# SyncE fetches one more column of an attention turn, a row at a time

**Profile.** One profiled execution on the slowest core, in us unless ns is written; L12 is line 12 of the kernel. 1 busy time (PEld: TensorE's weight loads), 2 busy tenths in 40 slices (PEclk: granted clock), 3 DMA queues, 4 the chain that ended last, 5 costly groups with the idle time before them and its releaser, 6 DMA issues. The chain is left out here.

```text
span 17237.5 us, 150545 instructions
## 1 busy us (share of the span) xinstructions
PE 5138.1 (30%) x46324; PEld 4704.4 (27%) x46324; DVE 7976.1 (46%) x9040; ACT 3632.0 (21%) x3618; POOL 12869.2 (75%) x13206
## 2 busy tenths in 40 slices
PE   1000000000233444444433444444442444444441
PEld 1000000000013434333432434343332434343431
DVE  2699888888873333333332333333331333333334
ACT  0122111111771111111111111111111211111111
POOL 5777777777777777777777777777777777777776
PEclk9999999999999767767765777777665777776775
DMA  9454444444763444444432444444441444444442
GB/s 304 126 157 153 146 146 145 143 144 146 274 228 102 126 120 125 121 121 122 126 109 78 126 120 126 120 126 121 121 122 48 144 121 126 121 126 121 126 120 75
DMA packets 785338, 2315.94 MB, mean 134 GB/s; under 512 B 271024, under 2 KB 296817, under 8 KB 784673
## 3 DMA queue, kind: packets, MB, share of 16 engines
q1 hardware_dynamic: 317072, 1544.98, 25.5%
q0 software_dynamic: 414240, 444.27, 15.0%
q10 hardware_dynamic: 54000, 326.42, 4.7%
HBM read 1406.91 MB, written 907.87 MB: 134 GB/s over the span
## 5 line engine op out<-in xcount | busy, mean ns | idle before, releaser
L534 POOL DMA_INDIRECT rows<-table,ring_ids x12050 | 11372.0, 944 | 3702.8 <-issue 3671.1
L903 PE MATMUL banks<-T,ein 128*128 128x198 bf16 x22050 | 2698.7, 299 | 6269.9 <-DVE rows L1314 6026.2
L903 PEld LDWEIGHTS banks<-T,ein 128*128 128x128 fp8e4 x22050 | 2475.6, 119 | 6493.1 <-issue 6361.1
L1317 DVE TENSOR_TENSOR logit<-rows,alpha_e 128x50 f32<-128x50 f32 x375 | 92.9, 248 | 6337.3 <-DMA rows<-table,ring_ids 6336.1
L1090 DVE TENSOR_TENSOR T<-banks,query 128x6272 fp8e4<-128x6272 f32 x300 | 1993.4, 6686 | 41.7 <-issue 41.7
L903 PE MATMUL banks<-T,z 128*128 128x198 bf16 x22050 | 1990.4, 248 | 19.4 <-DMA z<-hot 17.7
L794 ACT ACTIVATE banks<-exps 128x825 f32<-128x825 f32 x750 | 618.3, 857 | 6353.3 <-DVE exps L1335 6353.3
L903 PEld LDWEIGHTS banks<-T,z 128*128 128x128 fp8e4 x22050 | 1918.0, 97 | 29.4 <-issue 28.2
L1338 DVE TENSOR_TENSOR X<-rows,banks 128x1600 f32<-128x1600 f32 x375 | 1120.7, 2988 | 755.7 <-ACT X L797 749.6
L1342 DVE TENSOR_TENSOR_SCAN S<-banks,X 128x1716 f32<-128x1716 f32 x375 | 1399.3, 3732 | 28.4
L871 PE MATMUL banks<-stat,ones 128*128 128x128 f32 x2 | 0.8, 502 | 4199.5 <-DVEq L1122 4199.5
(11 more groups left out here) (249 smaller groups left out, 5563.7 us busy)
## 6 DMA issues: line engine op xcount, KB each, us to landing
ein<-hot SPq DMA_DIRECT2D x450, 784.0 KB
z<-hot SPq DMA_DIRECT2D x450, 784.0 KB
sums<-stage_rows ACTq DMA_DIRECT2D x375, 850.0 KB
hot<-T SPq DMA_DIRECT2D x300, 784.0 KB, 3.4
rows<-table,ring_ids POOLq DMA_INDIRECT x12050
conv_dst<-z SPq DMA_DIRECT2D x25, 4000.0 KB, 21.8
ein<-conv_dst SPq DMA_DIRECT2D x125, 800.0 KB, 6.2
msgs<-z SPq DMA_DIRECT2D x125, 800.0 KB, 3.9
```

Of the source, the lines that this page charges most:

```text
L534: return pool.indirect_dma_start(out=out_, out_offset=None, in_=table_, in_offset=at(col))
L903: last = nc.tensor.matmul(picked[n % 3].rearrange("p t r -> p (t r)"), hot_in[h][:, i, :], T3[:, h * HALF + i, :], start=(h + i == 0), sto ...
```

**Old kernel.**

| what | before |
|---|---|
| time, median of 3 runs (lowest to highest) | 17225.21 us (17223.0 to 17225.28) |
| profiled execution: its time, its span | 17239.24 us, 17237.5 us |
| busy share of the span: GpSimd, VectorE, TensorE, ScalarE | 75%, 46%, 30%, 21% |
| mean granted TensorE clock | 0.789 |
| attention turns, all layers | 75 |
| a TensorE column of the sample turn: first half, second half | 7.2 us, 4.4 us |
| VectorE in one slot, from the end of its wait for the gathers to the slot handed back | 11 us |
| SyncE, load issued to TensorE's first matmul on it | 4.8 us |

**Task.**

```python
def gat_layer(x, src, dst, Ws, Wd, a_s, a_d, b):
    xs = (x @ Ws).reshape(n, H, C)
    xd = (x @ Wd).reshape(n, H, C)
    al_s = jnp.einsum('nhc,hc->nh', xs, a_s)
    al_d = jnp.einsum('nhc,hc->nh', xd, a_d)
    e = leaky_relu(al_s[src] + al_d[dst], negative_slope=0.2)
    m = segment_max(e, dst, num_segments=n)
    ex = exp(e - m[dst])
    alpha = ex / segment_sum(ex, dst, num_segments=n)[dst]
    return segment_sum(xs[src] * alpha[:, :, None], dst, num_segments=n).reshape(n, H * C) + b
```

**Change tried.** GpSimd no longer gathers column 23 of slot 2. SyncE copies its 128 rows from `table`, each with a DMA of its own whose address comes from a register. The ids of that column are laid out once in a new DRAM tensor, and in each turn they are read into registers in eight groups of 16. Two groups are issued at the end of the turn before, once slot 2 has been handed back, and two more behind the loads for each of TensorE's first three columns. Before the loads for the fourth column SyncE waits until all 128 rows have landed and tells VectorE, which waits for that in slot 2.

```diff
+ROW_SLOT, ROW_COL, RG = 2, J - 2, 16
+        row_ids = dram("row_ids", (ITER, P), i32)
 @@ SyncE, ahead of the layout of TensorE's ids
+                sp.dma_start(row_ids.rearrange("i p -> p i"),
+                             src.rearrange("(p i b j) -> b j p i", i=ITER, b=SLOTS, j=J)[ROW_SLOT, ROW_COL]).then_inc(row_ids_turned, 16)
 @@ SyncE, gat_layer
+                def fetch_rows(it, first):
+
+                    _, nodes = nc.values_load_multi_w_load_instructions(
+                        row_ids[bass.ds(it, 1), first:first + RG], engines=(mybir.EngineType.SP,),
+                        min_val=0, max_val=N - 1, skip_runtime_bounds_check_because="ids of nodes lie in 0..N-1")
+                    for i, node in enumerate(nodes):
+                        sp.dma_start(slot_rows[first + i:first + i + 1, ROW_SLOT, ROW_COL, :],
+                                     table[bass.ds(node, 1), :]).then_inc(rows_landed, 16)
+
                 def turn(it, last):
                     for n in range(NPE):
+                        if n == 3:
+                            sp.wait_ge(rows_landed, 16 * P)
+                            sp.sem_clear(rows_landed)
+                            sp.sem_inc(rows_here, 1)
                         for h in range(2):
                             held(hot_free[h], (L * ITER + it) * NPE + n + 1)
                             sp.dma_start((ein, z)[h][:, 0:HB // 4],
...
                         if n == 3 and not last:
                             load_alphas(it + 1)
+                        if n < 3:
+                            for g in range(2 * n + 2, 2 * n + 4):
+                                fetch_rows(it, g * RG)
+                        if n == NPE - 1 and not last:
+                            start_rows(it + 1)
+
+                def start_rows(it):
+                    held(slot_ready, (L + 1) * CHUNKS + it * SLOTS + ROW_SLOT + 1)
+                    for g in range(2):
+                        fetch_rows(it, g * RG)
 
                 load_alphas(0)
+                start_rows(0)
 @@ SyncE, before the layers
+            sp.wait_ge(row_ids_turned, 16)
 @@ GpSimd, edge_turn
-                    for j in range(J - by_pe[b]):
+                    for j in range(J - by_pe[b] - (by_pe[b] > 0 and b == ROW_SLOT)):
 @@ VectorE, gat_pass
-                        dve.wait_ge(gat_gathered[b], (ONE_STEP - 16 * BY_PE[b]) * (L * ITER + it + 1))
+                        dve.wait_ge(gat_gathered[b], (ONE_STEP - 16 * (BY_PE[b] + (b == ROW_SLOT))) * (L * ITER + it + 1))
+                        if b == ROW_SLOT:
+                            dve.sem_inc(dve_turn, 1)
+                            dve.wait_ge(rows_here, L * ITER + it + 1)
```

More of the change, by code:

```diff
@@ L253, in build @@
         pe_taken = sem("pe_taken")
+        row_ids_turned, rows_landed, rows_here = sem("row_ids_turned"), sem("rows_landed"), sem("rows_here")
         split_loaded = [sem(f"split_loaded{k}") for k in range(2)]
```

**Effect.** The edit hardly moved the run time (-0.49%).

The changed kernel takes 17141.87 us (median of 5 runs, 17140.82 to 17144.73) against 17225.28 us before on the same chip (17223.0 to 17228.25): the ratio is 0.9951, with a 95% interval of 0.9937 to 0.9966, or 83 us less. 17145 us were forecast. In the profiled executions the span falls from 17237.5 to 17140.7 us; the profiled execution of before was some 14 us above the median of its timed runs, that of after was among its own.

A forecast was written before the change was run, and what follows sets the result against it. The prediction took GpSimd's back-to-back gathers to set the pace of the attention layers. From 17225 us it took 94 us for gathers left out and added 14 us for one more layout: 17145 us, between 17115 and 17330.

The forecast's parts named there:

- the predicted gain: GpSimd in the attention layers: one gather less in each of 75 turns, 1.25 us each, removes 94 us.
- The rows cost nothing: SyncE in attention turns: its 128 rows are free while its loop is shorter than a turn of about 147 us.
- 0.56 us a row: SyncE's back-to-back issues with register addresses in attention turns: 0.56 us apart, 72 us for 128 rows.
- 43 us a turn for reading the ids: SyncE's loop in attention turns: 115 us remain for the rows, 72 us go to issues, 43 us to reading ids.
- 26 us a turn: SyncE's reading of ids in attention turns: estimated from about 200 ns a register load, inside the 43 us.
- The term that missed: Ahead of GpSimd's scatter: a seventh layout of ids should move it by about 87 / 6 = 14 us.

**Why the prediction was right in the sum, and wrong in one term.**

**The main cause.** The kernel is faster because GpSimd, which sets the pace of an attention turn, issues one indirect gather less in each of 75 turns. A gather takes 0.944 us and 0.305 us of issue gap, so 75 x 1.249 = 94 us was the predicted gain. Between the start of the first attention layer and the last fetch of nodes the traces show 12135.2 us before and 12042.9 us after, 92.3 us less. With the gather left out and SyncE's row copies left out as well, so that this column was not fetched at all, the same stretch was 12041.3 us.

**The rows cost nothing, as predicted, because SyncE's loop is shorter than GpSimd's turn.** The prediction followed the loop from slot 2 handed back to slot 2 handed back: eight groups of rows, the landing, one column's load and products, and VectorE's work on the slot. With 0.56 us a row, the distance of two issues of stores ahead of the layers, it left 43 us a turn for reading the ids. That was too dear: the trace shows 0.41 us from one row to the next, some 53 us a turn instead of 72. From the handing back to the fourth column's load it shows 99.6 us, hence about 128 us for the loop against a turn of 147.4 us. The loop is also seen by itself: in the first turns of each layer, where VectorE waits for no gather at first, a turn takes 127 to 131 us. That a longer loop sets the pace shows when each row is copied twice: the turn grew to 170.5 us with the loop, and the kernel took 19012.76 us, with GpSimd waiting 1679.7 us for slots. GpSimd's lead over VectorE did not save it, because a lead is used up once and a loop that is too long costs in every turn.

**The reading of ids, the cost that no row of before showed.** Each group reads the tensor's address and then 16 ids in one load (1.88 us). The address takes 1.09 us at the median, and 4.0 us (up to 4.8) for the three groups of eight that follow the issue of a column's loads at once. Behind a column's loads some 6 us pass from the second load's issue to the first row (8122.86 + 0.35 to 8129.15 us), about 3.2 us where no load runs ahead; over a turn that is some 34 us for the eight groups, inside the 43 us that were left. The durations of the loads themselves, added up, come to the same 34 us a turn. The Trainium skill ("Runtime: NRT & Kernel Launch", section Instruction fetch mechanics) gives about 200 ns for a register loaded from HBM, from which the prediction estimated 26 us a turn. The trace differs: 1.88 us for 16 ids are 0.12 us each, but a load of the address comes with every group. The measurement decides: 34 us.

**The term that missed: 14 us for one more layout of ids.** The ids of TensorE's columns are laid out once, by six transfers of SyncE ahead of a scatter of GpSimd; the change adds a seventh. The prediction took the 87 us from the first of the six to the scatter, divided them by six and added a seventh part. The traces do not bear that out. SyncE issued six layouts in 69 us, in the kernel before and with the seventh moved to the last turn of the convolution; it issued seven in 64 us in the changed kernel, and in 69 to 73 us in the three other kernels that have seven. The scatter came at 413.24 and 413.71 us behind six, and at 408.13 to 416.71 us behind seven. The issue of the second one takes 30 or 31 us where there are six, and 23 to 25 us where there are seven, so that the row does not grow by a sixth and dividing by the count was not allowed. Why seven take about as long as six was not found out.

**The sum.** 17225 - 94 + 14 = 17145 us was forecast, 17141.87 us measured. Without the missed term the sum would be 17131 us, so some 10 us were given back after all. The seventh layout alone made the kernel before 6.5 us slower, with an interval from 9 us faster to 22 us slower. The timed gain is 83 us and that of the traces 97 us; the timed interval (a ratio of 0.9937 to 0.9966, 59 to 109 us) holds both, and the profiled execution of before was itself 14 us above its timed median. The traces say where to look. From the first scatter to the end they show 16824.3 us before and 16823.4 us with the seventh layout alone, 16732.6 us after and with the layout moved, and 16730.3 us without the row copies. So nearly all that differs between executions beyond the gathers left out lies ahead of the first scatter. By this sum, which is an estimate, the scatter of a timed run comes at some 399 us before the change and at 407 us after it. On the other chip it comes at 407 us before, at 415 us with the seventh layout alone, at 414 us in the changed kernel without the row copies, and at 413 us with the layout moved to the convolution's last turn. All four kernels with the new tensor of ids are thus 6 to 8 us later, also the one that lays the ids out elsewhere. The cause stays open: no run has the new tensor without its layout. So 92 us were gained and not 94, some 8 us were given back and not 14, and that the forecast came within 3 us of the measured time is in part luck.

**What to carry to other kernels.**

When one engine issues its instructions back to back, a piece of its work given to an idle queue gains the full pitch of that engine's instruction, as long as the new owner's loop, counted from the release that it waits for to the next such release, closes before the turn does. Write that loop down with its waits and compare it with the turn; here 128 us fitted into 147 us, and 171 us made every turn as much longer as it was too long. Do not price one more DMA by dividing the time of a row of them by their number unless a trace shows that they run one behind the other.

**What the runs showed that was not expected.**

Reading ids into SyncE's registers is two loads, and the first, of the tensor's address, took 4.0 us at the median right behind the issue of a column's loads of 1.5 MB, and 1.09 us elsewhere. A copy of one 272-byte row occupies SyncE for 0.228 us, but the next starts 0.41 us after it; a second copy with the same id added 0.34 us a row. TensorE's columns came late for VectorE by 880 us in all against 56 us before (the changed kernel, then the kernel before; columns: us in total, times, longest):

```profile
DVE sq L1340 <- PE banks L933: 879.8, 107, 25.9
```

```profile
DVE sq L1310 <- PE banks L903: 56.2, 6, 10.7
```

That cost next to nothing, since VectorE had to wait for the gathers of the same slots: that wait fell from 6336.1 to 5376.0 us.
